# A graph network's last update: one half made tile by tile in the message pass, the rest in slots, and turned one-hots made by ScalarE

## Chip, cores and metric

One Trainium2 chip, one of its cores (engines PE = TensorE, DVE = VectorE, ACT = ScalarE, POOL = GpSimd, SP = SyncE). The metric is the device time of one launch in microseconds; lower is better.

## The reference

3125 nodes with 256 features each, 50000 edges sorted by target, 64 features an edge, all float32. Four layers, each with a residual; the change is in the third.

```python
h = jnp.maximum(_layernorm(x, axis=-1), 0.0)
x = x + gcn_then_gat(h, ...)                      # first layer
h = jnp.maximum(_layernorm(x, axis=-1), 0.0)
x = x + gated_messages(h, ..., edge_attr_64, ...) # second layer
h = jnp.maximum(_layernorm(x, axis=-1), 0.0)
# third layer, _L2_gnn_ref(h, edge_index, W_msg, b_msg, W_upd, b_upd, gamma, beta):
msg_in = jnp.concatenate([x[row], x[col]], axis=-1)
messages = jax.nn.relu(msg_in @ W_msg + b_msg)
aggregated = jax.ops.segment_sum(messages, col, num_segments=x.shape[0])
h = jax.nn.relu(jnp.concatenate([x, aggregated], axis=-1) @ W_upd + b_upd)
mu = jnp.mean(h, axis=-1, keepdims=True)
var = jnp.mean(jnp.square(h - mu), axis=-1, keepdims=True)
return (h - mu) * jax.lax.rsqrt(var + LN_EPS) * gamma + beta
# x = x + that; then the fourth layer, attention over 8 heads of 32 on the same edges
```

## The kernel before, in words

Nodes are 26 tiles of 128 rows (NT; one more than the nodes need). X holds the features, acc the sums by target, H the rows of a layer, HT their transpose. The edges are cut into 416 steps (STEPS) of at most 128 edges that all go to one tile; 16 steps are a round, so there are 26 rounds. In each layer GpSimd gathers the source rows of a step from a table in memory by an indirect DMA (gather_rounds, L687), into a ring of 16 places; TensorE multiplies them with a one-hot of the local targets (scatter, L1148), VectorE adds the product to the target tile of acc (add_step, L1664). Steps at the end that have no edges all read one row. The engines' lists are written by hand, each in its own block, and semaphores tie them together. A class Phase only counts: `ph.at(what, n)` is the value that a semaphore has after n events of the phase.

**The message pass (g3).** The product of a node's row with W_msg is made once a node: the source's half is the gathered table table_msg, the target's half lies in Q. Per four steps: TensorE transposes four one-hots (msg_T, L1437), ScalarE copies them out (msg_evac, L1011), TensorE multiplies them with Q, which gives each edge its target's half (msg_q, L1445), VectorE adds that to the gathered rows (L2060), ScalarE does the ReLU (L1022), TensorE scatters the four steps before, VectorE adds them. VectorE also makes the one-hots (four_onehots, L1976) and adds a bias to one tile of X per round (bias_tile, L1984).

**The update (n4, n4b), behind it.** A loop over tile pairs: VectorE copies the sums to G (n4_copy, L2077), TensorE transposes them (n4_turned, L1474), ScalarE copies out these and the tile's own transposed row from HT (n4_evac, L1030, L1032), TensorE adds up the bias (a row of ones times row_upd, L1484) and four 128-row blocks of W_upd (L1487), ScalarE does the ReLU into H (L1040), VectorE takes the statistics (L2085). Then norm_scales over all 26 tiles (L384 to L394, with ScalarE's square root L424); then ScalarE normalises (L1048), GpSimd multiplies by gamma (times_gamma, L675), VectorE adds to X and takes statistics (L2100, L2095); norm_scales over all tiles again; then the projection for the heads: ScalarE normalises with ReLU (norm_row, L761), TensorE transposes (L1091), ScalarE copies out (evac_tile, L752), TensorE multiplies (L1108), VectorE adds the bias and copies the 16 score columns (score_columns, L1704, L1706), SP stores pairs of tiles to table_heads (store_rows, L509). GpSimd gathers of the attention pass (g4) only when all 13 stores have landed. It clears acc for that pass (L725, 128x7072) as soon as the sums are copied.

The third layer's input, that is the second layer's update (n3, n3b), is already issued in slots: one loop over s, in which each stage works on another tile pair, with statistics closed in parts (SIXES, part_var, part_sqrt, part_rstd).

## Time and profile before

| | |
|---|---|
| median of 3 runs | 3428.46 us (3425.68 to 3429.05) |
| the profiled execution | 3435.48 us |
| its span | 3433.6 us |
| mean granted clock of TensorE | 0.873 |
| busy: PE, PEld, DVE, ACT, POOL | 2542.9, 1807.8, 2358.7, 1238.3, 2190.6 us |
| instructions: PE, DVE, ACT, POOL | 11170, 6774, 2727, 2233 |

The span is the time between first and last instruction; PE is matmuls, PEld the weight loads beside them. A float32 matmul shows as two records of each. Busy time is a mean over stages that differ; the rows further down are read stage by stage.

### The profile page before, as it was taken

How to read it: one execution, taken by the hardware profiler on the slowest of the kernel's cores; microseconds unless marked ns; L12 is line 12 of the kernel's file. 1: busy time of each engine (PE TensorE's matmuls, PEld its weight loads, DVE VectorE, ACT ScalarE, POOL GpSimd, SP SyncE). 2: the span in 40 equal slices, each digit the busy share in tenths (PEclk: the TensorE clock that was granted, in tenths of full speed). 3: DMA queues.
4: the chain of work that ended last, by engine and by line, in shares of the span. 5: the costliest groups of instructions: out<-in, count | busy, mean ns of one | idle time of the engine just before them, and what ended most of it. 6: DMA issues, size and time to landing. Idle time of an engine off the chain costs nothing. (4 is left out here: it accounts for less than half of the span.)

```text
span 3433.6 us, 57353 instructions
## 1 busy us (share of the span) xinstructions
PE 2542.9 (74%) x11170; PEld 1807.8 (53%) x11171; DVE 2358.7 (69%) x6774; ACT 1238.3 (36%) x2727; POOL 2190.6 (64%) x2233
## 2 busy tenths in 40 slices
PE   4779999964676665688888898888889636666661
PEld 3456666642454443466666676666666424444440
DVE  8766666644666666666666546777774448888888
ACT  2122222212333333566666453333333423333331
POOL 0067777737777774677777407777771367777774
PEclk8789999986877777799999999999999867777776
DMA  3145555544444443688888613333332044444441
GB/s 90 45 142 173 174 171 169 172 100 114 126 125 126 125 125 47 212 263 261 264 261 263 141 47 102 103 102 102 101 102 24 29 120 129 127 127 128 128 89 37
DMA packets 235559, 453.84 MB, mean 132 GB/s; under 512 B 49949, under 2 KB 149685, under 8 KB 235446
## 3 DMA queue, kind: packets, MB, share of 16 engines
q0 software_dynamic: 99840, 274.68, 30.6%
q1 hardware_dynamic: 135606, 178.02, 15.4%
q14 instruction: 87, 0.71, 0.1%
q8 instruction: 26, 0.43, 0.0%
HBM read 380.24 MB, written 72.28 MB: 132 GB/s over the span
## 5 line engine op out<-in xcount | busy, mean ns | idle before, releaser
L1664 DVE TENSOR_TENSOR acc<-acc,psum 128x256 f32 (+2 forms) x2080 | 877.5, 422 | 417.2 <-PE psum L1148 259.8
L1148 PE MATMUL psum<-G,onehot 128*128 128x256 f32 x2496 | 770.0, 404 | 147.4 <-DVE acc L1664 126.1
L1148 PEld LDWEIGHTS psum<-G,onehot 128*128 128x128 f32 x2496 | 426.0, 190 | 377.0 <-DVE acc L1664 277.5
L687 POOL DMA_INDIRECT G<-table_gcn,srcI x416 | 394.9, 949 | 304.5 <-DVEq L1620 175.0
L687 POOL DMA_INDIRECT G<-table_msg,srcI x416 | 394.8, 949 | 173.7 <-issue 87.4
L687 POOL DMA_INDIRECT G<-table_gate,srcI x416 | 407.0, 978 | 146.9 <-issue 89.2
L1302 PE MATMUL psum<-G,onehot 128*128 128x258 f32 (+1 forms) x576 | 229.5, 553 | 3.9 <-DVE G L1856 1.0
L1180 PE MATMUL psum<-w_gate,HT 128*128 128x256 f32 x832 | 218.8, 386 | 0.0
L687 POOL DMA_INDIRECT G<-table_heads,srcI x144 | 151.1, 1049 | 92.5 <-DMA table_heads<-H 48.9
L866 ACT ACTIVATE HT<-HT 128x512 f32<-128x512 f32 x104 | 65.5, 630 | 367.3 <-DVE HT L1673 367.3
L1996 DVE SCALAR_TENSOR_TENSOR G<-H,G 128x256 f32<-128x256 f32 x416 | 175.7, 423 | 31.7 <-issue 15.0
L1445 PE MATMUL psum<-Q,H 128*128 x832 | 196.8, 379 | 0.0
L1180 PE MATMUL psum<-w_gate,Q 128*128 128x256 f32 x736 | 190.2, 381 | 0.0
L2060 DVE TENSOR_TENSOR G<-G,psum 128x512 f32<-128x512 f32 x208 | 143.0, 688 | 58.9 <-PE psum L1445 49.0
L1022 ACT ACTIVATE G<-G 128x1024 f32<-128x1024 f32 x104 | 109.9, 1057 | 193.9 <-DVE G L2060 193.9
L687 POOL DMA_INDIRECT HT<-table_gat,srcI x144 | 148.1, 1029 | 43.9 <-issue 29.9
L687 POOL DMA_INDIRECT HT<-table_heads,srcI x144 | 147.9, 1027 | 43.9 <-issue 33.2
L1180 PEld LDWEIGHTS psum<-w_gate,HT 128*128 128x128 f32 x832 | 155.3, 191 | 37.9 <-issue 18.3
L687 POOL DMA_INDIRECT G<-table_gat,srcI x144 | 145.1, 1008 | 44.4 <-issue 29.5
L1302 PEld LDWEIGHTS psum<-G,onehot 128*128 128x128 f32 x576 | 147.3, 273 | 39.5 <-issue 2.9
L687 POOL DMA_INDIRECT Q<-table_heads,srcI x128 | 135.1, 1056 | 39.0 <-issue 29.9
L1445 PEld LDWEIGHTS psum<-Q,H 128*128 128x128 f32 x832 | 150.0, 190 | 16.1
(313 smaller groups left out, 4989.4 us busy)
## 6 DMA issues: line engine op xcount, KB each, us to landing
H<-gate_rows SPq DMA_DIRECT2D x416, 128.0 KB
gate_rows<-HT SPq DMA_DIRECT2D x52, 512.0 KB
HT<-dloc_rows SPq DMA_DIRECT2D x52, 512.0 KB, 4.4
gate_rows<-Q SPq DMA_DIRECT2D x46, 512.0 KB
HT<-in_edge_attr SPq DMA_DIRECT2D x52, 128.0 KB
G<-table_gcn,srcI POOLq DMA_INDIRECT x416
G<-table_gate,srcI POOLq DMA_INDIRECT x416
G<-table_msg,srcI POOLq DMA_INDIRECT x416
```

Source lines behind the costliest of these rows:

```text
L687: pool.indirect_dma_start(out=places[b][:, k, 0:width], out_offset=None, in_=table, in_offset=bass.IndirectOffsetOnAxis(ap=srcI[:, step:st ...
L866: nc.scalar.activation(space.gates[b][:, 2 * j:2 * j + 2, :], space.gates[b][:, 2 * j:2 * j + 2, :], ACT.Tanh, scale=0.5).then_inc(gate("g ...
L1022: nc.scalar.activation(G[:, 4 * q:4 * q + 4, 0:D], G[:, 4 * q:4 * q + 4, 0:D], ACT.Relu).then_inc(g3("relu"), 1)
L1148: nc.tensor.matmul(banks[4 + k % 2][:, 0:D], onehot[:, k, :], G[:, k, 0:D], start=True, stop=True).then_inc(ph("mm"), 1)
L1180: nc.tensor.matmul(place, space.hidden[b][:, h, k % 2, k // 2 * P:(k // 2 + 1) * P], w_gate[:, h, :], start=h == 0, stop=h == 1).then_inc( ...
L1302: nc.tensor.matmul(banks[SUM_BANKS[k % 4]][:, 0:D + w], onehot_b[(2 * b + k // GROUP) % RING][:, k % GROUP, :], G_b[b][:, k, 0:D + w], sta ...
L1445: nc.tensor.matmul(banks[k // 2][:, (k % 2) * D:(k % 2 + 1) * D], onehotT_msg[:, 4 * q + k, :], Q[:, bass.ds(tile_of[4 * q + k] * D, D)], ...
L1664: nc.vector.tensor_tensor(acc[:, bass.ds(reg, 1), 0:width], acc[:, bass.ds(reg, 1), 0:width], banks[sums_in[k % len(sums_in)]][:, 0:width] ...
L1996: nc.vector.scalar_tensor_tensor(out=r, in0=gate_in[:, 4 * q + k, :], scalar=1.0, in1=r, op0=ALU.add, op1=ALU.mult).then_inc(gate("gated"), 1)
L2060: nc.vector.tensor_tensor(r, r, banks[k // 2].rearrange("p (k d) -> p k d", k=2), ALU.add).then_inc(g3("sum"), 1)
```

## The change

- In the message pass, TensorE's transposes of the one-hots and ScalarE's copies of them are gone. SP loads each round's local targets (row dloc_rows, bf16) to all partitions, into one of two places in H; ScalarE makes the turned one-hots from them, four steps at a time: Abs(target - partition), then ReLU(1 - that).
- In each round of the message pass one tile's own half of the update is made: ScalarE copies its transposed row from HT, TensorE multiplies it with the first two blocks of W_upd into bank 6, VectorE adds b_upd (now a full tile, loaded at the start, instead of row_upd) and writes it over the tile in HT.
- Behind the pass, update, normalisation, residual, second normalisation and projection are one loop over 47 slots per engine. In slot s: transposes of acc's tile s and its product (A), the normalisation of tile s-9 (NORM_AT; B), the projection of tile s-18 (HEADS_AT; C). Statistics are closed for five tiles at a time (FIVES; the last part has six). Gamma stays with GpSimd, which now does it before it clears acc. VectorE no longer copies the sums. The slots are unrolled; before, loops of two tiles.
- Renamed semaphores (own and gathered to h and row) in the fourth layer change nothing else.

```diff
@@ SP
+            for it in range(ROUNDS):
+                if it > 0:
+                    sp.wait_ge(*g3.at("oh_evac", 4 * it - 3))
+                sp.dma_start(dlocT_msg[it % 2], dloc_rows[it * SG:(it + 1) * SG].rearrange("(o e) -> o e", o=1)
+                             .broadcast_to([P, SG])).then_inc(g3("dloc_in"), 16)
@@ GpSimd
-            pool.wait_ge(*n4.at("agg", NT))
+            times_gamma(n4, H, gam_msg)
+            pool.wait_ge(*n4.at("tr", 2 * NT))
             pool.memset(acc[:, :, :], 0.0).then_inc(acc_cleared, 1)
-            times_gamma(n4, H, gam_msg)
@@ ScalarE, message pass
-                act.wait_ge(*g3.at("oh_tr", 4 * j + 4))
-                nc.scalar.activation(onehotT_msg[:, (4 * q) % ROUND:(4 * q) % ROUND + 4, :],
-                                     banks[2].rearrange("p (k n) -> p k n", k=4), ACT.Copy).then_inc(g3("oh_evac"), 1)
+                if q == 0:
+                    act.wait_ge(*g3.at("dloc_in", 16 * it + 16))
+                if reused:
+                    act.wait_ge(*g3.at("qmm", 4 * j - ROUND + 4))
+                place = onehotT_msg[:, 4 * q:4 * q + 4, :]
+                nc.scalar.activation(place, dlocT_msg[b][:, 4 * q * P:(4 * q + 4) * P].rearrange("p (k n) -> p k n", k=4),
+                                     ACT.Abs, bias=iota_col[:, 0:1], scale=-1.0).then_inc(g3("away"), 1)
+                act.wait_ge(*g3.at("away", j + 1))
+                nc.scalar.activation(place, place, ACT.Relu, bias=ones[:, 0:1], scale=-1.0).then_inc(g3("oh_evac"), 1)
@@ TensorE, message pass
-                    if not (last_round and q == 3):
-                        msg_T(j + 1, q + 1, True)
                     msg_q(j, q, tile_of, not (first_round and q == 0))
...
+                    if q == 2:
+                        own_products(it, not first_round)
@@ VectorE, message pass
                 bias_tile(it)
+                dve.wait_ge(*g3.at("own_mm", 2 * it + 2))
+                nc.vector.tensor_tensor(HT[:, bass.ds(it, 1), :, :].rearrange("p a b c -> p (a b c)"), banks[6][:, 0:D],
+                                        b_upd[:, :], ALU.add).then_inc(g3("own_half"), 1)
@@ TensorE, slots
+            for s in range(NT + HEADS_AT + 1):
+                c = s - HEADS_AT
+                if 1 <= c < NT + 1:
+                    pe.wait_ge(*n4b.at("ht", c))
...
+                        nc.tensor.matmul(banks[6 + (c - 1) % 2][:, 0:GW], G[:, (c - 1) % 2, i * P:(i + 1) * P], w_heads[:, i, :],
...
+                if 0 <= c < NT:
+                    pe.wait_ge(*n4b.at("h", c + 1))
...
+                if s < NT:
...
+                        nc.tensor.transpose(banks[s % 2][:, i * P:(i + 1) * P], acc[:, s, i * P:(i + 1) * P],
...
+                if 1 <= s < NT + 1:
+                    pe.wait_ge(*n4.at("ht", s))
...
+                        nc.tensor.matmul(banks[2 + (s - 1) % 2][:, 0:D], HTs[:, (s - 1) % 2, i, :], w_a[:, 2 + i, :],
```

**TensorE's list, top of a round of the message pass** (`psum<-ident,onehot` is a transpose, `psum<-Q,H` the product with Q, `psum<-G,onehot` a scatter). Before:

```order
L368 UNCONDITIONAL_BRANCH
L368 ISA
L350 TENSOR_LOAD step_row
L1433 ISA
L1437 MATMUL psum<-ident,onehot 128x128 x4
L1444 ISA
L1445 ISA
L1445 MATMUL psum<-Q,H 128x256
```

Now:

```order
L372 UNCONDITIONAL_BRANCH
L372 ISA
L354 TENSOR_LOAD step_row
L1468 ISA
L1471 ISA
L1472 ISA
L1472 MATMUL psum<-Q,H 128x256
```

The transposes are gone; branch and load of the step table stay ahead of the first product.

**VectorE's list, end of a round of the message pass**, now:

```order
L1709 TENSOR_TENSOR acc<-acc,psum 128x256
L2029 ISA
L2029 TENSOR_TENSOR X<-X,b_add 128x256
L2111 ISA
L2112 REGISTER_ALU
L2112 TENSOR_TENSOR HT<-psum,b_upd 128x256
L372 REGISTER_ALU
L372 COMPARE_AND_BRANCH
```

The row L2112 is new, between the add to X and the next round's one-hots.

**VectorE's list behind the message pass.** Before, the add to X and its statistics stood in a loop of their own, the same for each tile:

```order
L2100 TENSOR_TENSOR X<-X,H 128x256
L2094 REGISTER_ALU
L2095 ISA
L2095 BN_STATS stats<-X 128x6
L368 REGISTER_ALU
L368 COMPARE_AND_BRANCH
```

Now one slot in which A, B and C all run, with a part's statistics closed in it:

```order
L2128 TENSOR_TENSOR H<-psum,b_heads 128x264
L2129 COPY nd<-psum 128x16
L2138 TENSOR_TENSOR H<-psum,HT 128x256
L2143 TENSOR_TENSOR X<-X,H 128x256
L1991 BN_STATS stats<-H 128x6
L1991 BN_STATS stats<-X 128x6
L404 TENSOR_TENSOR mean<-stats 128x5
L405 TENSOR_TENSOR gap<-stats 128x5
L406 TENSOR_TENSOR var<-stats 128x5
L407 SCALAR_TENSOR_TENSOR gap<-gap 128x5
L409 SCALAR_TENSOR_TENSOR var<-var,gap 128x5
L411 TENSOR_SCALAR var<-var 128x5
```

Scores of tile s-20, sum of tile s-1, add to X of tile s-11 and two statistics stand side by side where each had a loop over all tiles.

## Rows read from the trace of the kernel before

**Rows 1.** Windows: us, busy us of PE, PEld, DVE, ACT, POOL; clock, DMA, GB/s.
```profile
2076.00:2206.00 130.00, 113.03 (x516) 83.61 (x516) 100.44 (x263) 43.09 (x53) 97.09 (x104) 1.00 0.36 103
...
2607.00:2684.00 77.00, 75.47 (x312) 54.05 (x312) 16.96 (x52) 26.37 (x78) 5.99 (x1) 0.96 0.00 0
2684.00:2712.00 28.00, 0.00 (x0) 0.00 (x0) 25.44 (x66) 13.21 (x28) 22.18 (x26) 0.58 0.00 0
```

**Rows 2.** Timeline, end of the message pass; start us, length us, engine, instruction, idle.
```profile
2590.92 0.95 POOL L687 DMA_INDIRECT G<-table_msg,srcI  x1 [0.30 <-issue]
...
2600.23 1.29 DVE L2060 TENSOR_TENSOR G<-G,psum 128x512 f32<-128x512 f32 x2 [1.54 <-DMA G<-table_msg,srcI]
...
2606.09 0.42 DVE L1664 TENSOR_TENSOR acc<-acc,psum 128x256 f32 x1 [0.22 <-PE psum L1148]
```

**Rows 3.** Timeline: last tile added and first gather of the last attention pass.
```profile
2754.38 0.43 DVE L1704 TENSOR_TENSOR H<-psum,b_heads 128x264 f32<-128x264 f32 x1 [0.40 <-PE psum L1108]
...
2758.03 0.99 POOL L687 DMA_INDIRECT G<-table_heads,srcI  x1 [48.89 <-DMA table_heads<-H]
```

**Rows 4.** Timeline: the first normalisation, then two tiles of the projection.
```profile
2683.94 0.20 DVE L384 TENSOR_TENSOR mean<-stats 128x26 f32<-128x26 f32 x1
...
2685.67 0.19 DVE L394 SCALAR_TENSOR_TENSOR nmr<-mean,rstd 128x26 f32<-128x26 f32 x1
...
2725.46 0.38 ACT L752 ACTIVATE pair_space<-psum 128x256 f32<-128x256 f32 x1 [0.68 <-PE psum L1091]
...
2726.93 0.38 ACT L752 ACTIVATE pair_space<-psum 128x256 f32<-128x256 f32 x1 [0.60 <-PE psum L1091]
```

**Rows 5.** Timeline, one round of the message pass.
```profile
2214.49 0.42 DVE L1984 TENSOR_TENSOR X<-X,b_add 128x256 f32 x1
...
2215.18 0.63 PE L1437 MATMUL psum<-ident,onehot 128*128 128x128 f32 x4 [1.17 <-DVE onehot L1976]
...
2216.71 0.69 DVE L2060 TENSOR_TENSOR G<-G,psum 128x512 f32<-128x512 f32 x1 [0.98 <-PE psum L1445]
...
2235.00 0.42 DVE L1984 TENSOR_TENSOR X<-X,b_add 128x256 f32 x1
```

**Rows 6.** Page part 5, gathers: count, busy us, mean ns, idle and its releasers.
```profile
L687 POOL DMA_INDIRECT G<-table_msg,srcI x416 | 394.8, 949 | 173.7 <-issue 87.4 <-PE psum L1148 48.3 <-DMA table_msg<-H 38.0
```

**Rows 7.** Groups by line, message pass, 2076 to 2600; the same columns.
```profile
L1445 PEld LDWEIGHTS psum<-Q,H 128*128 128x128 f32 x829 | 149.5, 190 | 16.1
...
L1022 ACT ACTIVATE G<-G 128x1024 f32<-128x1024 f32 x103 | 108.9, 1057 | 189.8 <-DVE G L2060 189.8
```

**Rows 8.** Groups by line, update and projection, 2606 to 2758.
```profile
L675 POOL TENSOR_TENSOR H<-H,gam_msg 128x256 f32 x26 | 22.2, 889 | 4.6 <-ACT H L1048 4.6
...
L2100 DVE TENSOR_TENSOR X<-X,H (+1 forms) x26 | 16.1, 623 | 1.9 <-POOL H L675 1.9
L761 ACT ACTIVATE pair_space<-X,nmr,rstd 128x256 f32 (+1 forms) x26 | 15.2, 589 | 0.6 <-DVE nmr L394 0.6
...
L1704 DVE TENSOR_TENSOR H<-psum,b_heads 128x264 f32 (+1 forms) x26 | 11.3, 433 | 27.8 <-PE psum L1108 27.8
L2085 DVE BATCH_NORM_STATS2 stats<-H (+1 forms) x26 | 11.1, 427 | 58.6 <-ACT H L1040 58.6
```

**Rows 9.** Windows: the third layer's update, which already runs in slots.
```profile
1959.00:2058.00 99.00, 89.73 (x452) 75.86 (x453) 43.49 (x124) 50.99 (x97) 5.65 (x1) 1.00 0.11 38
```

**Rows 10.** Groups by line, whole span: the gate pass's one-hots of four steps.
```profile
L925 ACT ACTIVATE onehot<-onehot,ones 128x512 f32<-128x512 f32 x104 | 75.1, 722 | 3.4
```

**Rows 11.** Page part 6: the loads of local targets in the attention passes.
```profile
HT<-dloc_rows SPq DMA_DIRECT2D x52, 512.0 KB, 4.4
```

**Rows 12.** Windows: last gathers of the message pass; part of the last attention pass.
```profile
2576.00:2600.00 24.00, 21.63 (x98) 15.92 (x97) 17.05 (x42) 7.67 (x9) 12.21 (x13) 1.00 0.89 77
...
2778.00:2980.00 202.00, 122.06 (x473) 83.42 (x473) 160.81 (x409) 75.15 (x199) 156.52 (x150) 0.73 0.46 127
```

**Rows 13.** One line's instructions, attention passes; ns min/median/max.
```profile
L1302 PEld LDWEIGHTS psum<-G,onehot x576: 186/332/363, 808.1 to 3348.5; 128*128 128x128 f32 x192
```

235 lines of the change are left out of this document (130 added, 105 removed).

## The prediction, made before the changed kernel ran

> **What bounds the kernel now.** Read the windows first. In the third layer's message pass [rows 1] VectorE is busy 100.4 us of 130, TensorE 113.0, GpSimd 97.1, the clock is 1.00: three engines near full. Behind it the update and the projection for the heads run from the last add, which ends at 2606.51 [rows 2], to the first gather of the last attention pass at 2758.03 [rows 3]: 151.5 us in which no gather runs, since every gather of that pass needs the whole stored table. The windows in it show one engine after the other: 77 us with TensorE busy 75.5 and VectorE 17.0, then 28 us with TensorE at zero while ScalarE normalises, GpSimd multiplies by gamma and VectorE adds [rows 1], then the projection at 2726.93 - 2725.46 = 1.47 us a tile [rows 4]. This is serial by construction: a statistics step over all 26 tiles ends each part. It is where a change pays in full.
>
> The message pass itself goes by a round of 16 steps: 2235.00 - 2214.49 = 20.51 us [rows 5]. GpSimd can give a gather every 949 ns plus 300 ns between two (the shortest idle in front of one, [rows 2]), 1.25 us, or 19.98 a round. Over 416 gathers that is 519.6 us; the pass's busy 394.8 and idle 173.7 less the 38.0 in front of the first [rows 6] give 530.5. So GpSimd waits 11 us in all for a chain of TensorE and VectorE whose round is half a microsecond too long, and 11 us is all that a faster chain can win there.
>
> **The tiles' update in slots.** All three parts of a tile (A: aggregate's half of the product, sum, ReLU, statistics; B: normalise, gamma, add to X, statistics; C: normalise, transpose, product for the heads) are now issued slot by slot, B 9 and C 18 slots behind A, with the statistics closed every five tiles. Nothing in the lists waits for all tiles. The work of one tile, from rows:
> TensorE: two times two transposes, 0.32 each pair (half of 0.63 for four, [rows 5]), and two products of four records at 0.19 [rows 7], 0.76 each: 2.2 us, where the update alone took 77/26 = 3.0 before; its own half and the bias matmul are gone from here.
> ScalarE: two evacuations of 0.38 [rows 4], two normalisations of 0.59 [rows 8], a ReLU between these, 0.5: 2.4 us.
> VectorE: scores 0.43, sum the same, add to X 0.62, two statistics of 0.43 [rows 8], and the copy of 16 score columns, between nothing and 0.43, taken at 0.2 as it is so short: 2.5, of which starts overlap a little, 2.4. Each closing of statistics costs 2685.86 - 2683.94 = 1.9 [rows 4], 1.7 without the square root in it; ten of them are 17 us, 0.7 a slot where A and B both run.
> GpSimd: gamma 0.89 a tile, never the longest.
> Slot by slot, the longest engine deciding: A alone, 9 slots, TensorE 1.1 and a hand-over, 1.25 each, 11.3. A and B, 9 slots, VectorE 0.43+0.62+0.86+0.7 less overlap, 2.3, 20.7. All three, 8 slots, VectorE 2.4+0.7 less overlap, 2.9, 23.2. B and C, 9 slots, VectorE 0.63+0.62+0.43+0.35 less overlap, 1.9, 17.1. C alone, 10 slots: the chain evacuate, normalise, transpose took 1.47; now TensorE has the previous tile's product (0.76) between evacuation and transposes, so 0.5+0.76+0.32+0.1 = 1.7, 17.0. First and last tile's run through the engines 2 us; the last tiles' statistics, which B and C need in the very slot in which they are closed, 2; from the last score add to the first gather 2758.03 - 2754.81 = 3.2 [rows 3], unchanged. Sum 96.5; **gain 151.5 - 96.5 = 55 us.**
> Bounds: below, VectorE without a gap, 26 x 2.4 + 17 = 79, with 3.2 behind it 82, gain 69. Above, each of the 47 slots as long as TensorE's 2.4 with its hand-overs, 115 with the end, gain 36. The nearest evidence that slots fill is the third layer's own update, written in this manner: 99 us with TensorE busy 89.7 [rows 9], 91% of its longest engine; 79/0.91 + 3.2 = 90, near my sum.
> GpSimd's clearing of acc (128x7072) moves behind gamma and before the gathers; it lies under C and is priced at nothing, at most 6 us if C were over by then. VectorE's priming moves ahead of the slots, under the first transposes.
>
> **The message pass.** Removed from TensorE are four transposes per four steps, and ScalarE's evacuation behind them. At the top of a round TensorE does the transposes (0.63) and only then the products, for which VectorE idles 0.98 [rows 5]. Without them the products start up to 0.6 sooner. Added on VectorE is one 128x256 add a round, 0.43 as in [rows 8], ahead of the same place, so it falls into that idle time. Added on TensorE are two matmuls a round, 0.76, against 4 x 0.63 = 2.5 taken away. So the chain's round becomes 20.51 - 0.98 + 0.43 to 20.51 - 0.5, about 20.0, at GpSimd's 19.98. ScalarE: per four steps an Abs and a ReLU over 512, each 0.72 [rows 10], and the ReLU of 1.06 [rows 7], plus a copy of 0.4 a round: 2.6 of 5.0 us, done ahead of need, since they wait for no one but old products and the loads. SP issues 26 loads of 512 KB; in the attention passes such a load lands in 4.4 us [rows 11] and it is issued a round ahead. It shares the DMA engines with the gathers, busy 0.36 [rows 1]; a gather may land 2 us later once a round, while the ring is 16 steps (20 us) deep: nothing.
> The end stays: the last gather is issued at 2590.92, yet VectorE waits for it until 2600.23 [rows 2], with the DMA engines busy 0.89 at 77 GB/s [rows 12]: the last steps, which are padding, all read one row, and they are slow. They start earlier if the pass is faster. Between 0 and -11 us, and +11 at worst (below). **Taken: -8 us.**
>
> **Sum.** -55 - 8 = -63 us. The profiled execution took 3435.5 (span 3433.6 us), the median of the runs is 3428.5, 7 less; the difference is applied to the median: 3365 us.
>
> **A rule weighed.** TensorE was busy 113.0 of 130 us at clock 1.00; in the attention pass 122.1 of 202 at 0.73 [rows 1, 12]. The changed pass has (2.5 - 0.8) = 1.7 us less in each 20: about 101 to 103 of 130, between the two rows, and no row says which side it falls on. The Trainium skill (TensorE: Matmul & The Clock Gate, Part 4) says that transposes do not count as activity for the clock. By it, taking them away cannot lower the clock, and the sum stands; if they counted, the rival below gains. No row of this trace has transposes alone, so it does not settle it.
>
> **The rivals.**
> Own half on the path: VectorE is the chain in the message pass and gets 26 adds more, and the idle at the round's top may come from the branch and the register load of TensorE, which stay. Then a round grows by 0.43: 26 x 0.43 = +11 instead of -8. For it: VectorE busy 77% with little idle that isn't waiting; against: the 0.98 of idle. 3428.5 - 55 + 11 = 3385. Chance 0.14.
> Slots with a round trip in each: every slot lasts as long as a chain over two engines, 2.4 us; gain 36: 3428.5 - 36 - 8 = 3384 to 3392. Against it are [rows 9]. Chance 0.08.
> Slower, through TensorE's clock in the message pass. At 1.2 GHz a weight load takes 332 ns for 190 [rows 13, 7]; 16 records for four steps are +2.3 us, less the 0.6 of the transposes, four times a round +6.8, less TensorE's slack of 20.5 - 17.8 = 2.7: +4.1 a round, +107 over the pass. It decides from 55/107, half of the pass at the low level; at three quarters of it 3428.5 - 55 + 80 = 3454. Chance 0.04.
> That the change doesn't do what it says is excluded by the lists of instructions: both moves are there.
>
> **Numbers.** Forecast 0.74, with its own range 3348 to 3380. The range 3345 to 3390 adds the first rival and most of the second. Under 0.2% (7 us) no measurement of this kernel can tell a difference: only a mixture of rivals gives that, 0.01. Faster 0.95, same 0.01, slower 0.04.
>
> **What would show it.** Right: from the last add to the first gather of the attention pass 90 to 105 us with VectorE busy over 70% in the middle; a round of 20.0 to 20.1 us; no idle of GpSimd over 0.3 between gathers; clock 1.00 in the pass. Wrong: a round at or over 20.5; a clock under 0.9 there; slots of 2.4 us at both ends; an attention pass whose length (from first gather to the span's end 675.6 us) has changed by more than 3.

## The result, and the profile after

The changed kernel takes 3403.31 us (median of 4 runs, 3400.13 to 3404.17) against 3428.32 us before (4 runs beside them, 3425.68 to 3429.05); the ratio is 0.9926, 95% interval 0.9913 to 0.9939. It is 25 us faster, where 63 were forecast, and lies above the stated range, which ends at 3390. The profiled execution took 3400.13 us, its span is 3398.3 us.

Split at three events, with the times from the two traces (the first gather of `table_msg`, the last score add of the message pass, the first gather of `table_heads`, the end):

| stretch, us | before | forecast | after |
|---|---|---|---|
| first gather of the message pass to its last add | 545.2 | about 537 | 544.7 |
| last add to first gather of the attention pass | 151.5 | 96.5 | 103.7 |
| from there to the end of the span | 675.6 | 675.6 | 694.5 |
| all three | 1372.3 | 1309 | 1342.9 |

The start of the first stretch lies between 2055.4 and 2062.1 us in all eighteen profiles of this study, with this change or without it, so the 6 us by which it differs between these two are not credited to the change. The update gave 48 of its 55 us, the message pass nothing, and 19 us were lost in a pass whose code nobody had touched. Of the signs that the prediction named, VectorE busy over 70% in the middle of the slots failed (52%), and so did the clock of 1.00 in the pass and the unchanged attention pass; the length of the slots, 90 to 105 us, came.

The timeline of the changed kernel at the two events, all engines and GpSimd alone, in place of [rows 2] and [rows 3]:

```profile
2600.14 0.66 PE L1526 MATMUL psum<-ident,acc 128*128 128x128 f32 x4 [0.62 <-DVE acc L1709]
...
2703.82 0.99 POOL L698 DMA_INDIRECT G<-table_heads,srcI  x1 [17.07 <-DMA table_heads<-H]
```

**The message pass.** First the windows of the changed kernel: the 130 us of [rows 1], then one round cut at its seams.

```profile
core 0: us, PE busy (x) PEld busy (x) DVE busy (x) ACT busy (x) POOL busy (x), PEclk, DMA share, GB/s
2076.00:2206.00 130.00, 112.81 (x439) 81.99 (x437) 100.30 (x269) 62.42 (x83) 97.13 (x104) 0.96 0.43 131
...
2215.00:2221.00 6.00, 5.30 (x23) 3.76 (x21) 5.31 (x14) 2.67 (x4) 4.75 (x5) 1.00 0.37 109
2221.00:2227.00 6.00, 5.44 (x23) 3.96 (x23) 4.36 (x12) 3.29 (x5) 4.50 (x5) 1.00 0.57 175
2227.00:2229.00 2.00, 0.76 (x4) 0.36 (x3) 1.60 (x5) 1.22 (x2) 1.39 (x3) 1.00 0.40 131
2229.00:2232.00 3.00, 3.00 (x7) 2.39 (x8) 1.46 (x5) 0.00 (x0) 2.39 (x3) 0.50 0.40 109
2232.00:2235.00 3.00, 2.56 (x10) 1.64 (x9) 1.79 (x4) 1.65 (x3) 1.61 (x3) 0.93 0.24 72
```

TensorE is as busy as before [rows 1], 112.8 of 130 us, though four of its transposes in every four steps are gone and only the two matmuls of the own half a round came in: a sign that what is left got longer. The last column but two shows it. From 2229 to 2232 us the granted clock is 0.50, the 1.2 GHz level, for about 3.7 us; just before it TensorE was busy 0.76 of 2 us. In windows of 1 us over 2080 to 2580 us the clock of the kernel before doesn't leave 1.00 in this profile (in two further profiles of the same pass it falls once, at 2109 and 2113 us), that of the changed one is 0.962 in the mean, with eleven such stretches, nearly always 41 us apart, two rounds. By the times of the bias add (L2029; L1984 before) the rounds come in two lengths, 19.75 us and 21.28 us, where before each took 20.51 [rows 5]. The timeline of the slow round's top, some rows left out:

```profile
2227.53 0.72 ACT L1030 ACTIVATE H<-H,ones 128x512 f32<-128x512 f32 x1
...
2228.91 3.01 PEld L1472 LDWEIGHTS psum<-Q,H 128*128 128x128 f32 x8 [1.64 <-issue]
2228.92 3.68 PE L1472 MATMUL psum<-Q,H 128*128 x8 [1.24 <-ACT H L1030]
...
2230.97 0.69 DVE L2105 TENSOR_TENSOR G<-G,psum 128x512 f32<-128x512 f32 x1 [1.21 <-PE psum L1472]
...
2232.63 0.69 DVE L2105 TENSOR_TENSOR G<-G,psum 128x512 f32<-128x512 f32 x1 [0.97 <-PE psum L1472]
```

The same four products in the kernel before, in the round of [rows 5], right behind the transposes:

```profile
2215.65 1.89 PE L1445 MATMUL psum<-Q,H 128*128 x8
```

Four products, eight records, take 3.68 us, where they take 1.89 at the full clock, and VectorE waits for them twice. TensorE is idle for 1.24 us ahead of them; the profile puts that down to ScalarE, but ScalarE was done at 2228.25, 0.67 us before.

**The slots.** The windows of the changed kernel: A and B fill, all three parts run, C runs off, and the whole.

```profile
2611.00:2632.00 21.00, 13.56 (x63) 11.13 (x64) 15.47 (x60) 13.37 (x38) 8.14 (x11) 0.92 0.00 1
2632.00:2655.00 23.00, 16.76 (x69) 12.50 (x68) 12.01 (x49) 10.28 (x28) 4.34 (x6) 0.85 0.07 24
...
2690.00:2704.00 14.00, 7.41 (x32) 4.80 (x30) 5.40 (x17) 3.86 (x9) 0.18 (x1) 0.98 0.25 84
2600.00:2704.00 104.00, 71.72 (x312) 53.00 (x312) 64.86 (x245) 52.87 (x140) 25.86 (x28) 0.93 0.10 35
```

In the middle, from 2632 to 2655, VectorE is busy 52% and TensorE 73%, and no engine decides. Two slots there take 6.9 us each (ScalarE's evacuation L1087 starts at 2638.35, 2645.23 and 2652.15; most others take about 2.7). The timeline of one of them and of the product ahead of it, in part:

```profile
2636.69 1.19 PE L1513 MATMUL psum<-w_heads,G 128*128 128x272 f32 x4 [0.18 <-ACT G L1073]
...
2641.42 0.17 DVE L411 TENSOR_SCALAR var<-var 128x5 f32<-128x5 f32 x1
...
2641.62 0.21 ACT L424 ACTIVATE nmr<-var 128x5 f32<-128x5 f32 x1 [2.59 <-DVE var L411]
2641.74 0.36 ACT L1073 ACTIVATE G<-psum 128x256 f32<-128x256 f32 x1
...
2642.15 2.18 PE L1513 MATMUL psum<-w_heads,G 128*128 128x272 f32 x4 [2.98 <-ACT G L1073]
...
2646.27 0.42 DVE L2138 TENSOR_TENSOR H<-psum,HT 128x256 f32<-128x256 f32 x1 [3.97 <-PE psum L1533]
```

ScalarE waits for a variance, behind it stands the evacuation that TensorE needs, and VectorE then waits for TensorE: where a closing of statistics stands at the slot's start, the slot is a chain over three engines. Not all of the 6.9 us is this wait. Behind it the same product takes 2.18 us and not 1.19, and the granted clock of this stretch is 0.85: part of the slot's length is the low clock that followed TensorE's 2.98 us of idle time.

**The attention pass.** The DMA queues between 2925 and 3237 us of the changed kernel, and what VectorE waits for there:

```profile
q0 software_dynamic: 10896, 30.70, 36.1%
q1 hardware_dynamic: 4112, 7.85, 7.3%
q14 instruction: 27, 0.22, 0.2%
...
DVE acc L1709 <- DVE acc L1709: 21.2, 92, 0.6
DVE Q L1909 <- issue: 15.3, 5, 3.5
```

The same two lines of the kernel before:

```profile
q14 instruction: 2, 0.02, 0.0%
...
DVE Q L1864 <- DVE acc L1664: 1.1, 4, 0.3
```

27 packets of instructions (8 KB each) come in, where before 2 came, and once per trip of the loop, three groups long, VectorE stands for about 3 us (2.9 to 3.5) and waits for nothing that the profile shows. The timeline of VectorE in the changed kernel at one such place:

```profile
3019.30 0.42 DVE L1709 TENSOR_TENSOR acc<-acc,psum 128x272 f32 x1
3023.17 0.17 DVE L1909 TENSOR_SCALAR Q<-psum 128x8 f32<-128x8 f32 x1 [3.45 <-issue]
```

L1909 is the first compute instruction of the loop's body, right behind the jump back. One 16-step group in three takes 24.6 to 25.2 us, the others 21.4 to 22.1 as before. Six of them, and the first and last trips as before, make the 19 us.

### The profile page after: what moved, and what is told of

Same layout as the page of the kernel before. It is cut to its first block and busy times, and to the rows that moved or that the text cites. A ratio compares the mean times of both kernels' runs of the same rounds, so it can differ in the third digit from the quotient of the medians.

```text
span 3398.3 us, 56034 instructions
## 1 busy us (share of the span) xinstructions
PE 2494.2 (73%) x10702; PEld 1770.5 (52%) x10703; DVE 2362.6 (70%) x6864; ACT 1312.7 (39%) x2839; POOL 2192.7 (65%) x2233
## 3 DMA queue, kind: packets, MB, share of 16 engines
q1 hardware_dynamic: 139492, 191.79, 16.7%
## 5 line engine op out<-in xcount | busy, mean ns | idle before, releaser
L1183 PEld LDWEIGHTS psum<-G,onehot 128*128 128x128 f32 x2496 | 430.0, 191 | 376.9 <-DVE acc L1709 279.5
L1472 PE MATMUL psum<-Q,H 128*128 x832 | 215.9, 407 | 32.6 <-ACT H L1030 32.4
L1337 PE MATMUL psum<-G,onehot 128*128 128x258 f32 (+1 forms) x576 | 212.9, 516 | 14.9 <-DVE acc L1709 10.6
L1472 PEld LDWEIGHTS psum<-Q,H 128*128 128x128 f32 x832 | 165.7, 202 | 66.8 <-issue 43.3
L698 POOL DMA_INDIRECT HT<-table_gat,srcI x144 | 147.5, 1024 | 43.9 <-issue 30.5
L1337 PEld LDWEIGHTS psum<-G,onehot 128*128 128x128 f32 x576 | 132.8, 250 | 46.8 <-DVE acc L1709 15.3
```

What stands on the lines that cost most here:

```text
L698: pool.indirect_dma_start(out=places[b][:, k, 0:width], out_offset=None, in_=table, in_offset=bass.IndirectOffsetOnAxis(ap=srcI[:, step:st ...
L1183: nc.tensor.matmul(banks[4 + k % 2][:, 0:D], onehot[:, k, :], G[:, k, 0:D], start=True, stop=True).then_inc(ph("mm"), 1)
L1337: nc.tensor.matmul(banks[SUM_BANKS[k % 4]][:, 0:D + w], onehot_b[(2 * b + k // GROUP) % RING][:, k % GROUP, :], G_b[b][:, k, 0:D + w], sta ...
L1472: nc.tensor.matmul(banks[k // 2][:, (k % 2) * D:(k % 2 + 1) * D], onehotT_msg[:, 4 * q + k, :], Q[:, bass.ds(tile_of[4 * q + k] * D, D)], ...
```

## The experiments

All are timed with the kernel before beside them on the same chip. The rows are from several chips, whose times for the kernel before differ by up to 7 us, so two rows are best compared by their ratios. In the table "pass", "slots" and "attention" are the three stretches of the table above, from one profile each, "clock" is TensorE's between 2080 and 2580 us.

| kernel | median, us | before beside it | ratio (95%) | pass | slots | attention | clock |
|---|---|---|---|---|---|---|---|
| changed | 3403.3 | 3428.3 | 0.9926 (0.9913-0.9939) | 544.7 | 103.7 | 694.5 | 0.96 |
| 64 memsets | 3403.0 | 3429.5 | 0.9921 (0.9907-0.9934) | 544.8 | 104.0 | 694.4 | 0.96 |
| 128 memsets | 3403.1 | 3429.5 | 0.9917 (0.9904-0.9931) | 535.9 | 112.6 | 694.6 | 0.99 |
| 240 memsets | 3404.9 | 3428.0 | 0.9928 (0.9914-0.9941) | 544.6 | 103.7 | 698.1 | 0.96 |
| 100 memsets | 3383.6 | 3430.2 | 0.9861 (0.9846-0.9876) | 545.9 | 103.6 | 675.7 | 0.96 |
| 228 memsets | 3387.6 | 3433.4 | 0.9868 (0.9853-0.9883) | 541.1 | 103.4 | 676.3 | 0.97 |
| kernel before, 28 memsets | 3452.8 | 3433.4 | 1.0056 (1.0042-1.0070) | 547.1 | 149.0 | 695.8 | 1.00 |
| transposes back, idle | 3422.7 | 3429.5 | 0.9987 (0.9978-0.9996) | 561.6 | 107.6 | 693.3 | 1.00 |
| idle matmuls | 3473.1 | 3429.5 | 1.0129 (1.0114-1.0145) | 610.3 | 104.7 | 693.1 | 1.00 |
| one-hots two fours ahead | 3403.5 | 3428.0 | 0.9925 (0.9911-0.9938) | 544.6 | 103.8 | 694.2 | 0.96 |
| idle transposes at the top | 3394.6 | 3428.0 | 0.9905 (0.9891-0.9919) | 535.3 | 105.0 | 695.0 | 1.00 |
| slots alone | 3420.1 | 3428.0 | 0.9976 (0.9967-0.9985) | 546.4 | 117.6 | 696.1 | 1.00 |
| own half in the slots | 3418.6 | 3430.2 | 0.9958 (0.9945-0.9972) | 536.2 | 127.5 | 695.9 | 0.96 |
| top and 100 memsets | 3377.7 | 3430.2 | 0.9847 (0.9834-0.9861) | 535.5 | 103.6 | 675.5 | 1.00 |
| the same, 82 of them ahead of the first pass | 3373.5 | 3433.4 | 0.9825 (0.9812-0.9839) | 536.8 | 103.3 | 675.8 | 1.00 |
| top, 100 memsets, late closings | 3373.0 | 3433.4 | 0.9829 (0.9815-0.9842) | 536.6 | 97.7 | 676.0 | 1.00 |
| all together | 3370.1 | 3435.2 | 0.9820 (0.9805-0.9834) | 536.1 | 97.9 | 676.3 | 1.00 |

### Where the attention pass lost 19 us

Theory: the loop's code is not kept but fetched again on each trip, and where the loop lies among the 8 KB packets decides. Rivals: TensorE's clock, the phase between gathers and VectorE. The edit only moves VectorE's code; VectorE waits some 23 us for the pass's first scores just behind it.

```diff
             dve.wait_ge(acc_cleared, 4)
+            for i in range(64):
+                nc.vector.memset(idle_cell[:, i:i + 1], 0.0)
             attention_phase(g4, HEADS)
```

> The changed kernel with 64 memsets of 512 bytes (128 partitions x 1) on VectorE just ahead of the last attention pass, where VectorE waits for the first gathers anyway; nothing else. The attention pass of the changed kernel is 19 us longer than before though its code is the same; in its trace the instruction queue moves 27 packets of 8 KB between 2925 and 3237 us where before it moved 2, and VectorE stands still for 3 us once per trip of the loop. Theory A, the place of the loop's code: 64 instructions shift the loop by half of a packet, the loop stays loaded again, first gather to end of span 675 to 679 us instead of 694.5, few instruction packets, total 3382 to 3388 us. Theory B, TensorE's clock or the phase of gathers and VectorE makes the 19 us: total 3400 to 3408 us, 27 packets or so as in the changed kernel.

> As the run with 64 memsets, but 128 of them: by the size of a packet (8 KB) and 64 bytes for an instruction, the loop then lies as in the changed kernel, one whole packet further. Theory A: the stall is back, the attention pass takes 692 to 700 us, total 3400 to 3410 us. If any shift away from the changed kernel's place helps, or the mere pause does, this run is as fast as the one with 64. Theory B: 3400 to 3410 as well, so the pair decides, not this run alone.

The run with 64 memsets refuted the theory as it stood; the one with 128 alone could not have decided: 26 and 27 packets, attention 694.4 and 694.6 us. The packets stayed as in the changed kernel, and so did the stand of 3 us, which theory B had as well. The next guess was a limit every 512 instructions.

> The changed kernel with 240 memsets of 128 x 1 on VectorE ahead of the last attention pass, where 64 and 128 changed nothing (3.0 to 3.5 us of standing still per trip of the loop, 26 and 27 packets of instructions in 312 us). Theory A2, a larger unit than 8 KB: the loop of about 305 instructions must not cross a limit of 512 instructions (32 KB); counted from the program's start it lies at 4.20 to 4.79 of such units in the kernel before (resident) and at 4.50 to 5.10 in the changed one, 4.63 to 5.22 and 4.75 to 5.35 with 64 and 128 more; with 240 it lies at 4.97 to 5.56, behind the limit but for the count's own uncertainty of some 60 to 100 instructions: attention pass 675 to 679 us, packets under 6, total 3382 to 3390 us (some of the memsets' 14 us may stick out of VectorE's 23 us of waiting). Rival B2, the stall has nothing to do with the place of VectorE's code: 25 to 27 packets and 694 us again, total 3400 to 3412 us.

It was refuted too: 27 packets, 698.1 us. The 3.6 us above the changed kernel are not memsets that stick out, since 228 of them cost 0.7 us further down; the six stands are longer here, 4.3 to 4.5 us each. What was left of the theory was a narrow window of good places. The one place known to be good was that of the kernel before, so the loop was put there, counted modulo 128.

> The changed kernel with 100 memsets of 128 x 1 on VectorE ahead of the last attention pass, so that its loop there begins two packets of 128 instructions (8 KB of 64 bytes each) behind the place that it has in the kernel before (instruction 2404 against 2148 by the order of instructions, 2148 + 256). Seen so far: begin 2148 (100 modulo 128) stays loaded, 2304, 2368, 2432, 2544 (0, 64, 0, 112) and the first attention pass's 658 (18) do not. Theory A3, the place within a packet decides and the window for it is narrow: under 6 packets of instructions between 2925 and 3237 us, no standing still of VectorE for 3 us, attention pass 674 to 679 us, total 3382 to 3388 us. Rival B2, something else in the slots' program makes it (the unrolled code of another engine, the history of the buffer): 25 to 27 packets and 3400 to 3406 us.

This hit. The queues and VectorE's waits in the run with 100 memsets:

```profile
q14 instruction: 3, 0.02, 0.0%
...
DVE acc L1710 <- DVE acc L1710: 20.5, 97, 0.2
DVE acc L1710 <- PE psum L1338: 6.6, 19, 0.7
DVE Q L1910 <- PE psum L1305: 1.4, 5, 0.3
```

The stand is gone, the attention pass takes 675.7 us, to 0.1 us what it took before, and the kernel is 20 us faster by an edit that computes nothing. It could still be something in the slots' program on which 100 acts by chance. So the same was done to the kernel before, towards the bad place, and to the changed one a second time at the same place modulo 128.

```diff
--- the kernel before
             dve.wait_ge(acc_cleared, 4)
+            for i in range(28):
+                nc.vector.memset(idle_cell[:, i:i + 1], 0.0)
             attention_phase(g4, HEADS)
```

> The kernel before, with nothing of the change, and 28 memsets of 128 x 1 on VectorE ahead of its last attention pass, so that the loop begins at instruction 2176, 0 modulo 128 as in the changed kernel, where it began at 2148 (100 modulo 128). Theory A3 (the place within a packet of 128 instructions): the kernel before gets slower by 16 to 20 us, 3444 to 3450 us, 25 to 28 packets of instructions in 312 us of that pass and a stand of 3 us per trip. Rival B2 (something else in the slots' program, on which the shift by 100 acted by chance): 3426 to 3431 us.

> The changed kernel with 228 memsets ahead of the last attention pass: the loop begins at 2532, again 100 modulo 128, but 228 modulo 256. With 240 it began at 2544 and was reloaded. Theory A3 with a unit of 128: stays loaded, attention pass and end 675 to 680 us (some memsets may stick out), total 3384 to 3391 us. If the unit is 256 or more: reloaded as with 240, 698 us, total 3402 to 3407 us.

The kernel before, with 28 memsets and none of the change, becomes 19 us slower, and its trace shows the changed kernel's signature:

```profile
q14 instruction: 25, 0.20, 0.2%
...
DVE acc L1665 <- DVE acc L1665: 21.7, 94, 0.6
DVE Q L1865 <- issue: 15.8, 5, 3.3
```

With 228 memsets the loop stays loaded (3 packets, 676.3 us), while 240, twelve instructions further, did not. These runs leave no rival to the place of VectorE's code: the same edit, memsets alone, turns the stand on in one kernel and off in the other.

The places themselves need a correction. The count used so far leaves out the instructions by which VectorE only waits for a semaphore (EventSemaphore). In the built program the loop's body has 367 instructions, 62 of them such waits, where that count has 305. With them the loop begins at 2642 in the kernel before and at 2796 in the changed one, and each memset adds one. Modulo 128, the good begins are 80 (100 and 228 memsets) and 82 (the kernel before), the bad ones 44 (64 memsets), 92 (240), 108 (none, and 128) and 110 (the kernel before with 28). The window of good places is narrow in this count as well, under 48 of 128. That 100 and 228 memsets hit it is partly luck: the two kernels' loops were taken to differ by 156 instructions and differ by 154.

The Trainium skill (Runtime: NRT & Kernel Launch, Instruction fetch mechanics) states the mechanism: most engines keep 32 KiB of instructions, 512 of them, in two pages of 16 KiB, filled in sequence, and a jump back to a page that is no longer there must wait for it. That a stand of 3 us follows the jump agrees. The sizes do not. If both pages are kept as long as the loop needs no third, a loop of 367 stays loaded from 146 places in a row of every 256, and is bad in one row of 110. Modulo 256 the good places here are 80, 82 and 208, and bad ones lie on both sides of each: 44, 108 and 110, 220 and 236. If reading ahead always drops the first page, every place is bad. Neither fits. By the 64 bytes an instruction that the page's sizes give, the body is 23.5 KB (an estimate), and a trip of 68 us brings some six packets, 48 KB: about two bodies.

The first attention pass is fetched again as well, in the kernel before too: 25 packets between 930 and 1240 us. There VectorE waits for TensorE at the first instruction of each group of steps anyway (15 times, 52.7 us in all, up to 4.2), and no stand shows.

```diff
+            for i in range(82):
+                nc.vector.memset(idle_cell[:, 40 + i:41 + i], 0.0)
             attention_phase(g1, 1)
...
-            for i in range(100):
+            for i in range(18):
```

> As the run with 100 memsets and the idle transposes at the top of the rounds, but 82 of the memsets stand ahead of the first attention pass and 18 ahead of the last: the first pass's loop (309 instructions) then begins at 740 and the last's at 2404, both 100 modulo 128. Theory: the first pass's reloads end too; one round in three is 21.4 us there and the others 21.0, and VectorE waits for TensorE where it stood for the code in the last pass, so 3 to 5 us are won, less up to 5 us of memsets: total 3372 to 3380 us, against 3377.7. If its reloads cost 3 us a trip as in the last pass, 3355 to 3362 us.

Half a hit: the time, 3373.5 us, is in the expected span, but the packets stayed (27). By the full count the first loop (374 instructions, 65 of them waits) begins at 886 here, 118 modulo 128, and in the last run, with 72 memsets, at 876, 108 modulo 128: neither is the 80 of the last pass's loop, and 108 is a bad place there. So the expected mechanism was not put to the test, and it is open whether that loop can stay loaded. The shift did something all the same. VectorE's waits between 930 and 1240 us, in the changed kernel and in this run:

```profile
DVE acc L1709 <- DVE acc L1709: 20.4, 88, 0.6
```

```profile
DVE acc L1713 <- DVE acc L1713: 20.5, 97, 0.2
```

The longest wait between two adds is 0.2 us in place of 0.6, as in the last pass where its loop stays loaded, and the first pass, from the start of its first group of 16 steps to that of its last, takes 537.6 us (537.5 in the last run) against 540.8 to 545.1 in the sixteen other profiles. Why, with as many packets, is open.

### Where the message pass's gain went

Theory: TensorE lacks activity without its transposes, the clock falls, and the fallen rounds eat what the others win. Rival, by the Trainium skill (TensorE: Matmul & The Clock Gate, Part 4): transposes don't count, and something else makes the clock fall. The two edits put work into the same place, for nobody's use; each is ahead of `msg_q` in `msg_round`.

```diff
+                    for k in range(4):
+                        nc.tensor.transpose(banks[2][:, k * P:(k + 1) * P], ones[:, :], ident[:, :])
                     msg_q(j, q, tile_of, not (first_round and q == 0))
```

> The changed kernel with four transposes of 128x128 of constants per four steps in the message pass, where the kernel before had its own, into a bank that nobody reads; they wait for nobody. In the changed kernel the granted clock is 0.5 for 3.8 us in every second round, the rounds alternate between 19.75 and 21.28 us. Theory A, TensorE's activity in the pass fell short by the four transposes: clock 1.00 all through, every round 19.7 to 20.0, last gather minus first gather 505 to 515 us instead of 529, total 3385 to 3390 us. Rival, transposes do not count for the clock (as the Trainium skill has it, TensorE: Matmul & The Clock Gate, Part 4): the dips stay, and rounds with TensorE's added 2.5 us take 20 to 22 us, total 3400 to 3415 us.

> As the run with four idle transposes per four steps, but with four matmuls of 128 columns (identity by ones) in their place, of about the same length. Both theories of the clock have it at 1.00 here: rounds 19.7 to 20.0 and total 3385 to 3390 us. If transposes count like matmuls this run and the other are alike within 2 us; if they do not, this one alone has the clock at 1.00. If both are at or over 3403, the round is set by TensorE's own length and not by the dips.

(In the second the line is `nc.tensor.matmul(..., ident[:, :], ones[:, :], start=True, stop=True)`.) The clock was 1.00 in both, and both were slower. So the part of the theory on the clock holds for transposes alone, and the price was wrong: rounds took 21.1 and 23.0 us. TensorE sits on the round's chain, and what is put there all through the round lengthens it: with 16 idle transposes, 2.5 us of work, a round grows from 19.75 to 21.1. This fits the kernel before with its rounds of 20.5: its transposes, 16 a round, went with a clock of 1.00 and cost time. The two edits are not alike in length, as had been expected: each transpose shows one record, each of the float32 matmuls two.

> The changed kernel with ScalarE's turned one-hots made two fours of steps ahead and not one, so that TensorE does not wait for them at the round's top (32.4 us in 26 waits in the changed kernel, 1.25 us each). Theory, that wait belongs to the idle time that lets the clock fall in every second round: TensorE starts its products 0.5 to 1 us earlier, fewer or no stretches at 0.5, mean clock between 2080 and 2580 us over 0.985, rounds 19.75 us, pass 10 to 16 us shorter, total 3387 to 3396 us. Rival: TensorE's registers for the round are loaded there and take as long as the one-hots, so nothing changes: rounds still alternate, total 3400 to 3406 us.

```diff
-                    if q < 3:
-                        msg_onehotT(it, b, j + 1, q + 1, not first_round)
+                    if q < 2:
+                        msg_onehotT(it, b, j + 2, q + 2, not first_round)
```

Nothing moved, as the rival had it: the wait for ScalarE in the profile is a label only. The nearest work that is left there is the loop's jump and the load of the round's registers on TensorE's queue; that was not tried apart.

If the transposes must be there for the clock and cost time on the chain, they belong where TensorE is idle, once a round:

```diff
+                    if q == 0 and not first_round:
+                        for k in range(4):
+                            nc.tensor.transpose(banks[2][:, k * P:(k + 1) * P], ones[:, :], ident[:, :])
                     msg_q(j, q, tile_of, not (first_round and q == 0))
```

> The changed kernel with four idle transposes of constants once a round (not once per four steps), at its top, where TensorE waits 1.25 us for ScalarE. Theory, that they fill idle time and count for the clock: clock 1.00 in the pass and rounds of 19.75 us throughout, total 3385 to 3394 us. Rival: a quarter of the transposes is too little for the clock, or they fall in front of TensorE's register loads and lengthen the top: stretches at 0.5 remain, total 3400 to 3410 us.

The windows of this run between 2100 and 2560 us, and the timeline of one round's top:

```profile
2100.00:2560.00 460.00, 398.54 (x1672) 291.97 (x1672) 364.10 (x974) 228.41 (x302) 348.21 (x368) 1.00 0.44 131
...
2225.85 0.63 PE L1490 MATMUL psum<-ident,ones 128*128 128x128 f32 x4 [0.94 <-issue]
...
2226.32 1.90 PE L1472 MATMUL psum<-Q,H 128*128 x8
```

The idle time in front is 0.94 us in place of 1.24, 0.63 us of work for nobody lies in it, and the products behind take 1.90 us. Rounds take 19.8 us, the last full ones 20.0. A single stretch at 0.5 is left, at 2574 us, in the last round, where the gathers of the padding are waited for. The pass is 9.4 us shorter, and the kernel 9 us faster than the changed one.

It isn't more because GpSimd now sets the pace. From the first to the last gather it takes 519.9 us, where it took 529.6 in the kernel before and 529.0 in the changed one, and the prediction had put the least at 519.6. At about 20.04 us a round it is slower than VectorE's 19.75, so that even without a fall of the clock the 0.76 us a round would not have come to 19 us.

The number of falls differs between executions of the same pass, so one profile isn't enough for the cause. Seven profiles have this pass without idle work on TensorE (one with the one-hots made earlier): five show eleven falls, one eight (228 memsets) and one three (128 memsets). The five with transposes at the top show none, or the one at 2573 to 2575 us. So the transposes do it, and not chance. Whether they do it as activity, or because the idle time in front of the round's work is 0.94 us and not 1.24, no run separates. With three falls the pass took 535.9 us, no more than with none: while GpSimd sets the pace, a few falls cost nothing.

### The parts alone

> The tiles' update in slots alone: the message pass is the one of the kernel before (four transposes on TensorE per four steps and ScalarE's evacuation, no loads of local targets, no own half), and TensorE makes the own half in the slots, by two more matmuls a tile from the turned rows that lie there; the bias is added in VectorE's sum. Own theory (the message pass gave nothing): rounds 20.5 us at clock 1.00; the two matmuls (0.76 a tile) cost up to 26 x 0.4 us where TensorE decides, from the last add to the first gather 104 to 115 us; attention pass 675 or 694 us by the place of its code; total 3385 to 3412 us. Rival, own half in the pass was the gain of the changed kernel: over 3415 us.

The pass is that of the kernel before (546.4 us, clock 1.00, with one fall at 2109 us), the slots take 117.6 us, a little over the span expected. Of the gain in slots, 33.9 us is the new order of the work and 13.9 us the own half being elsewhere. With the attention pass's 20 us of fetching in it, this leaves 8 us of gain in all, against 25: the total, 3420.1 us, lies where the rival had it. The own half's place is worth 14 us, but in the slots and not in the pass.

> The changed kernel with the own half made in the slots (two more matmuls a tile from the turned rows that lie there, the bias in VectorE's sum) and not in the message pass; the turned one-hots still come from ScalarE. It tells the worth of the own half's place. TensorE has 0.76 us less in a round, VectorE one add of 0.43 less, so the clock falls as often or more often (mean 0.94 to 0.965 between 2080 and 2580 us): message pass 523 to 532 us, from last add to first gather 104 to 115 us against 104 of the changed kernel, total 3403 to 3415 us. If the own half in the pass was on VectorE's chain and cost 0.4 us a round, the pass is 10 us shorter and the total under 3400 us.

The pass is 8.5 us shorter than in the changed kernel, with the same mean clock: only two of its rounds are over 20.9 us, where there are eleven, and the gathers run at GpSimd's pace nearly throughout (521.3 us from first to last). So with 0.76 us less on TensorE a round can make good a fall of the clock. The own half in the pass does cost something, then, but only beside the falls. The slots, the same code as in the run before, took 127.5 us and not 117.6, and the total of 3418.6 us is above both spans expected. The windows of the slots in the two runs, that one first:

```profile
2604.00:2722.00 118.00, 89.79 (x416) 70.75 (x416) 65.69 (x245) 53.55 (x140) 26.55 (x27) 0.96 0.09 32
```

```profile
2594.00:2722.00 128.00, 100.47 (x416) 77.68 (x416) 65.59 (x245) 53.73 (x140) 26.48 (x28) 0.87 0.08 29
```

The same 416 matmuls, 89.8 us busy at a clock of 0.96 and 100.5 at 0.87. The run with 128 memsets shows the same trade: its pass had only three falls of the clock, 535.9 us, and its slots, at 0.82, took 112.6 in place of 104. That these two passes ended early isn't the reason by itself: in the three runs with transposes at the top and the changed kernel's slots the pass ended as early, and the slots took 103.3 to 105.0 us. What else lowers the clock there was not tried.

### Better versions

> As the run before, and with the four idle transposes at the top of each round of the message pass, which gave 9 us alone. By theory A3 both gains add: 3373 to 3380 us. By B2: 3392 to 3397 us.

The two gains add, but for some 2 us: 3377.7 us, a ratio of 0.9847 where the two apart add up to 0.9840.

> As the run with 100 memsets and the idle transposes, and the square root and the reciprocal that close five tiles' statistics stand at the end of their slot on ScalarE and VectorE and not at its start, where nobody in the same slot needs them (not for the last six tiles). In the changed kernel a slot with two closings takes 6.9 us against 2.6, because ScalarE waits for VectorE's variance before it evacuates for TensorE, and VectorE for TensorE's products: a round trip over three engines. Theory: four to seven slots lose that round trip, each 1.5 to 3 us: slots 92 to 99 us from last add to first gather against 103.6, total 3366 to 3374 us. Rival: the clock of TensorE (0.93 in these slots) and the arithmetic of the engines set the slots, the closings cost only their own 1.9 us: 102 to 105 us, total 3375 to 3380 us.

```diff
+                def sqrt_parts(late):
+                    ...
+                sqrt_parts(False)
                 c = s - HEADS_AT
...
+                sqrt_parts(True)
```

(and `rstd_parts` on VectorE likewise: `part_sqrt` and `part_rstd` of the first four parts at the end of their slot.) The slots take 97.7 us in place of 103.6, and 97.9 in the last run; of the twelve profiles with the changed kernel's slots ten show 103.3 to 105.0, the other two 107.6 and 112.6. TensorE in this run, where the closings of both parts meet:

```profile
2636.57 1.18 PE L1521 MATMUL psum<-w_heads,G 128*128 128x272 f32 x4 [0.68 <-ACT G L1077]
2638.72 0.44 PE L1528 MATMUL psum<-ident,H 128*128 128x128 f32 x2 [0.96 <-ACT H L1080]
...
2640.53 1.19 PE L1521 MATMUL psum<-w_heads,G 128*128 128x272 f32 x4 [0.28 <-ACT G L1077]
```

This slot is 4.0 us and not 6.9. Over all slots the longest is now 4.4 us, and TensorE's longest wait for the evacuation 2.1 us, against 2.98; it stands at the last six tiles, whose closing was left early. The medians differ by too little to show the gain by themselves (ratios 0.9847 and 0.9829 with overlapping intervals); it is read from the stretch.

> The changed kernel with all that helped: idle transposes at the top of the rounds, late closings, 72 memsets ahead of the first attention pass and 28 ahead of the last, so that the first pass's loop begins at 730 (90 modulo 128) and the last's at 2404 (100 modulo 128). Theory: the window of places is narrow and the first loop, four instructions longer, ended just outside it; at 90 it stays loaded (under 6 packets between 930 and 1240 us instead of 25 to 27), 3 to 5 us are won: 3365 to 3371 us. Rival: its reloads have another cause and stay (25 to 27 packets): 3367 to 3376 us, by the 4 us that its run with 82 memsets won.

3370.1 us, the fastest, 33 us below the changed kernel and 0.982 of the one before; the first pass's packets stayed (27), as the rival said. The time lies in the spans of both.

## Why the prediction was wrong

**Slots: right in kind, 7 us short, and in part by luck.** Forecast 96.5 us, measured 103.7. By stage, forecast and measured (from the starts of ScalarE's instructions of each part): A alone 11.3 and 10.6; A and B 20.7 and 16.7; all three 23.2 and 29.6; B and C 17.1 and 21.8; C alone and the ends 24.2 and 24.5; 0.5 us lies ahead of them. The term that was mis-sized is the closing of statistics, taken as 1.9 us of VectorE's own time. It is a chain over three engines, and the slots where two of them meet are some 4 us longer than the rest, part of it at the low clock; moving it within the slot gave 6 us back. The middle two stages were priced 11 us too low, and 4.7 us of that come back because the first two were priced too high: VectorE's add to X, taken at 0.62 us, took 0.42 in the slots. TensorE's products were priced at 0.76 us by the weight loads of [rows 7]; they take 1.03 and 1.19 us from first start to last end at the full clock, which cost nothing where A ran alone (slots of 1.1 us, forecast 1.25). The bounds (gain 36 to 69) held: it was 48. (The lower one is 35.5, by 47 slots of 2.4 us and 3.2 behind them.) The rival of a round trip in every slot did not come, only in the slots with closings.

**Message pass: the chain right, the clock wrong.** "About 20.0" a round was right where the clock stayed: 19.75, and VectorE's idle time did take in the own half. The rival "own half on the path" (+11 us) didn't come: rounds at the full clock take 19.75 us with it. The rival "clock falls" did, in small: it was put at over half of the pass at the low level or nothing, chance 0.04. In truth eleven stretches of some 3.7 us, 8% of the pass, cost 1.53 us each in their round, 17 us in all. Rounds of 19.75 and 21.28 us in turn come to 20.5 in the mean, the length that they had before. That ate the 8 us that the forecast took for the pass, and all of the 10 or so that GpSimd's pace left to win (the run with transposes at the top). The step that failed here is the price "+107 over the pass, decides from 55/107": it took the gain for safe unless the clock fell for long. It took TensorE's slack of 2.7 us a round to cover a fall first; in the trace each fall lies behind the round's top, where VectorE has nothing left to do, and its 1.8 us on four products (3.68 in place of 1.89) come out as 1.5 us of round at once.

**The rule weighed.** The Trainium skill (TensorE: Matmul & The Clock Gate, Part 4) has it that transposes do not count as activity. The prediction drew from it that taking them away cannot lower the clock. Here the measurement disagrees: four transposes of constants a round, nothing else, and the clock is 1.00 with at most one fall in place of eleven; sixteen, and there is none. The measurement decides: with these transposes, float32 against an identity, the clock holds in this pass, and without them it falls.

**Attention pass: not foreseen.** "Unchanged" was the step that failed for the most, 19 us of the 38 by which the forecast missed. Its own check (a change by more than 3 us) caught it. No rival spoke of where unchanged code lies. The profile could have: the list of DMA queues in the kernel before shows two packets of instructions in 312 us of the last pass and 25 in the first, so one of two like loops was being fetched again, and the change put 154 more instructions ahead of the other on VectorE. The rule of the Trainium skill (Runtime: NRT & Kernel Launch, Instruction fetch mechanics) could have given that rival, though not the good places.

**Sum.** -47.8 in the slots, -0.5 in the pass, +18.9 in the attention pass, -29.4 in these three stretches of the profiles, -25 in the medians. The 4 us between the two are not traced: the profiled execution before was 7 us above its median, the one after 3 us below. With both losses mended and the slots as they were, the kernel is at 3377.7 us, beside 3365 forecast.

## What to carry to other kernels

Look at the packets of the instruction queue in each long loop, before and after any edit ahead of it on the same engine: if they come once per trip, shift the loop by some instructions where its engine waits anyway, and try several places; count every instruction, waits too. Before work is taken from TensorE, look at the granted clock in windows of a microsecond and not in the mean alone: a mean of 0.96 stood for the loss of the pass's whole gain. Look also at what the next slowest engine leaves to win. Work that holds the clock is free only where TensorE is idle, and a small closing step belongs at the end of a slot, behind everything that another engine waits for.

## What the hardware showed that was not expected

- The same loop on VectorE is loaded once or fetched again on every trip, with 2.9 to 4.5 us of standing behind the jump, by where it begins: with every instruction counted, 80 and 82 modulo 128 good, 44, 92, 108 and 110 bad. Twelve instructions, 228 memsets or 240, are 22 us of the attention pass (676.3 and 698.1).
- The falls of the clock come behind the idle time at the round's top and are a whole number of rounds apart, but how many come differs between executions: with the same code in the pass there were eleven in the changed kernel's profile (mostly 41 us apart) and three in that of the run with 128 memsets (140 us apart). What decides it is open.
- The waits' list named ScalarE for 30.5 us of TensorE's idle time; when ScalarE was made to be done a whole four of steps earlier, not a microsecond of it went.
